# Attention with a sliding window and a 4-bit feed-forward: v split into fp16 halves ahead of its transpose, and another order in VectorE's slots

## The chip, the cores and the metric

One Trainium2 chip; the program runs on one of its cores. The metric is the device time of one execution in microseconds (us). PE is the matrix engine TensorE (PEld its weight loads), DVE is VectorE, ACT is ScalarE, POOL is GpSimd, SP is SyncE, which here only issues DMAs.

## The reference, cut to what matters

```
x: [32, 64, 512] fp32 (batch, channels, positions); ctx the same; 8 heads of 8 channels, window 16
q = Wq LN(x) + bq;  k = Wk ctx + bk;  v = Wv ctx + bv            (pointwise over channels)
dots[h,t,w] = q[h,:,t] . k[h,:,t-8+w] / sqrt(8);  attn = softmax over w
x1  = x + Wo (sum_w attn[h,t,w] v[h,:,t-8+w]) + bo
out = x1 + (LN(x1) @ W4 -> fp16) + bias                          (W4: 512x512, 4-bit, dequantised)
```

## The kernel before, in words

The 32 batches are taken in 8 steps of 4 batches. A step has 8 slots, and every engine runs its own program, written out slot by slot (`step` of each engine); the engines meet only through semaphores. The 512 positions are cut into 32 blocks of 16; a block sees 32 keys. Products are made precise by splitting each operand into an fp16 main part and an fp16 rest, three products per pair.

In slot s, with "cur" the running step, PE makes the scores of bank s+1 (24 matmuls, L1125), DVE takes row maxima of bank s (L843), PE subtracts them (L1135), ACT takes the exponential (L644) and lays the window mask into the bank again (L650). Later slots take the same blocks on: DVE sums rows and inverts (L849, L855; even slots), POOL normalises (L492), PE turns the probabilities (L1150), ACT writes their fp16 main part `pt` (L659), DVE the rest (L859, `rest_of_probs`, quarter s-5 of the step), PE multiplies with v (L1168, 24 matmuls, quarter s-6), ACT takes out (L670). The tail of one step so overlaps the head of the next. Beside this, each step carries the projections of the next step's q, k, v (PE, slots 2 to 5; L1088, L1096, L1105), the output projection (L1186, slots 5, 6) and the residual and its moments of the step before (slots 6, 7), and the feed-forward of the step two before (slots 0 to 2).

v goes this way: PE writes it to PSUM (`ps_m`, channel half by half). ACT adds the bias and writes fp32 `v32` (L627, slots 5, 6). DVE transposes 32x32 tiles of it (L826 `turn_v`, slots 6, 7) into `vt32`. ACT writes the fp16 main part (L636 `main_of_v`, slots 0, 2 of the next step), POOL the rest (L478 `rest_of_v`). DVE spreads both into `v_diag`, one instruction for each of 4 batches and each half of the blocks (L837 `v_diagonals`): part 0 (blocks 0 to 15) all four in slot 2; part 1 one each in slots 5 and 6, and two in slot 1 of the step after. A first batch of a part waits until the values of the step before that read this part are done (semaphore `valued`); for part 1 that is PE's quarter 7, which is in slot 5 of PE. The output projection into `ps_m` waits until the next step's v has left that bank (`v_out`, signalled by ACT).

The moments of x two steps ahead (L785 `moments_x`) stand in slot 5; SP loads that x in slot 2, and ACT normalises x of the next step (L540 `norm_x`) in slot 2. The last step ends after slot 4 in a hand-written order (`ending`).

Of the kernel before, what the change touches and what calls it, by code (L numbers as in the profile page):

```python
# [100 lines left out]
def build(nc, x, ctx_in, wq, bq, wk, bk, wv, bv, wo, bo, qweight, qzeros, scales, g_idx, bias, out):  # L101
# [4 lines left out]
    with ExitStack() as es:  # L106
# [23 lines left out]
        v32 = sb("v32", [P, 2, TP])  # L130
        vt32 = sb("vt32", [P, 2 * NU * KB])
        v_parts = sb("v_parts", [P, 2, 2 * NU * KB], F16)
        v_diag = sb("v_diag", [P, 2 * 2, NU, HH, NB, HD], F16)
# [404 lines left out]
        def _(act):  # L538
# [91 lines left out]
            def main_of_v(at, part):  # L630
                if part == 0:
                    act.wait_ge(vt_ready, at.after(2, 1))
                if at.k > 0:

# [681 lines left out]
```

## Time and profile before

| what | value |
|---|---|
| median of 3 runs | 341.56 us (339.91 to 343.05) |
| the profiled execution | 341.25 us, of which the profiled span 339.2 us |
| PE busy / DVE busy / ACT busy / POOL busy | 279.2 / 283.2 / 251.5 / 187.3 us |
| instructions of DVE / ACT / POOL | 476 / 492 / 146 |
| clock granted to PE, mean over the span | 0.935 of full |
| longest waits (engine idle, on whom) | POOL L478 on ACT L636 61.3; ACT L644 on PE L1135 52.2; PEld L1135 on DVE L843 34.0; DVE L859 on ACT L659 11.7 |

All rows below are of that one execution. The rows of stretches give from:to, length, then busy us (instructions) of PE, PEld, DVE, ACT and POOL, the clock granted to PE (PEclk), the busy share of the DMA engines and GB/s. A timeline row is: start in us from the start of the span, duration in us (of all instructions in the row, from first to last), engine, line, operation, output<-inputs, count; what stands in brackets is the idle time before it and what ended it. In a row of groups, after the bar: busy us in all, mean ns of one; then the engine's idle time before them. Idle time of an engine that is not behind costs nothing.

### The profile page before, as it was taken

What the parts mean: (1) busy time and instruction counts of PE and PEld (TensorE: products, weight loads), DVE (VectorE), ACT (ScalarE), POOL (GpSimd) and SP (SyncE); (2) the same over time, 40 slices, a digit from 0 to 9 for tenths busy, and PEclk for the clock granted to TensorE, in tenths of its full rate; (3) what the DMA queues carried; (4) which work ended last, traced back from release to release, by engine and by line L of the source; (5) the groups of instructions that cost most, each with busy time, mean ns of one, the idle gap of its engine ahead of it and who ended that gap; (6) DMA issues with size and microseconds to landing.
All of it is one profiled execution on the core that took longest, in us unless ns stands there. A gap on an engine that the chain in (4) does not pass through costs nothing.

```text
span 339.2 us, 9521 instructions
## 1 busy us (share of the span) xinstructions
PE 279.2 (82%) x3809; PEld 191.2 (56%) x3809; DVE 283.2 (84%) x476; ACT 251.5 (74%) x492; POOL 187.3 (55%) x146
## 2 busy tenths in 40 slices
PE   6945884879978997879799878799797988687884
PEld 2322544866666567556586467556655566475842
DVE  5689798778999799969997899868997599889565
ACT  4632685799599959978699969795896959474852
POOL 8710683467254785359546974567543954573310
PEclk9955599789999999999989999989997999899999
DMA  4885216722662176404751376116530446000303
GB/s 139 171 123 98 62 32 74 142 68 40 119 94 67 32 100 118 130 0 58 171 89 64 48 172 96 62 34 80 129 77 1 52 100 101 2 2 0 129 0 124
DMA packets 148551, 27.10 MB, mean 80 GB/s; under 512 B 135572, under 2 KB 139800, under 8 KB 148508
## 3 DMA queue, kind: packets, MB, share of 16 engines
q1 hardware_dynamic: 147644, 25.98, 39.2%
q10 hardware_dynamic: 864, 0.53, 0.8%
q8 instruction: 30, 0.49, 0.6%
q14 instruction: 13, 0.11, 0.1%
HBM read 13.91 MB, written 4.19 MB: 53 GB/s over the span
## 4 chain that ended last, share of the span: by engine, by line
PE 31%; DVE 27%; ACT 21%; issue 11%; SPq 4%; POOL 3%; DMA 2%; ACTq 0%; DVEq 0%; POOLq 0%
DVE v_diag L837 11%; ACT att L670 6%; PE ps_s L1125 5%; PE ps_m L1186 5%; PE ps_o L1168 4%; SPq L388 4%; DVE row_sum L849 4%; DVE row_max L843 3%; PE ps_s L1135 3%; PE ps_m L1105 3%; PE ps_t L1150 3%; PE ps_m L1096 2%; ACT pt L659 2%; ACT ps_s L650 2%; ACT v_parts L636 2%
## 5 line engine op out<-in xcount | busy, mean ns | idle before, releaser
L492 POOL TENSOR_TENSOR probs<-probs,inv_sum 128x1024 f32<-128x1024 f32 x32 | 61.2, 1913 | 33.9 <-DVE inv_sum L855 33.9
L644 ACT ACTIVATE probs<-ps_s 128x512 f32<-128x512 f32 x64 | 38.2, 598 | 52.2 <-PE ps_s L1135 52.2
L1168 PEld LDWEIGHTS ps_o<-pt,v_diag 128*128 128x128 f16 x1488 | 50.8, 99 | 37.8 <-issue 23.5
L478 POOL TENSOR_TENSOR v_parts<-vt,v_parts 128x1024 f16<-128x1024 f32 x16 | 35.0, 2189 | 61.3 <-ACT v_parts L636 61.3
L1125 PE MATMUL ps_s<-k_diag,q_diag 128*128 128x64 f16 x1536 | 61.4, 201 | 5.4 <-DMA k_diag<-k_parts 2.7
L1168 PE MATMUL ps_o<-pt,v_diag 128*128 128x64 f16 x1488 | 54.6, 195 | 13.0 <-ACT att L670 8.9
L1125 PEld LDWEIGHTS ps_s<-k_diag,q_diag 128*128 128x128 f16 x1536 | 59.2, 103 | 8.7 <-issue 4.6
L837 DVE TENSOR_SCALAR v_diag<-v_parts,batch_of_row 128x2048 f16<-128x2048 f16 x64 | 60.5, 986 | 1.5 <-PE ps_o L1168 1.5
L843 DVE TENSOR_REDUCE row_max<-ps_s 128x16 bf16<-128x512 f32 x64 | 42.3, 662 | 21.8 <-PE ps_s L1125 21.4
L859 DVE TENSOR_TENSOR pt<-ps_t,pt 128x512 f16<-128x512 f32 x62 | 42.2, 681 | 11.7 <-ACT pt L659 11.7
L1135 PE MATMUL ps_s<-row_max,minus_ident 128*128 128x512 bf16 x64 | 26.3, 411 | 26.9 <-DVE row_max L843 26.5
L670 ACT ACTIVATE att<-ps_o 32x256 f32<-32x256 f32 x124 | 46.0, 371 | 1.2
L1150 PE MATMUL ps_t<-ident,probs 128*128 128x128 f32 x248 | 39.2, 283 | 0.0
L659 ACT ACTIVATE pt<-ps_t 128x512 f16<-128x512 f32 x62 | 37.1, 599 | 2.4 <-PE ps_t L1150 1.7
L849 DVE TENSOR_REDUCE row_sum<-probs 128x32 f32<-128x1024 f32 x32 | 38.6, 1207 | 0.0
L650 ACT ACTIVATE ps_s<-window 128x512 f32<-128x512 f32 x62 | 37.6, 606 | 0.1
L1150 PEld LDWEIGHTS ps_t<-ident,probs 128*128 128x128 f32 x248 | 32.3, 146 | 4.0 <-issue 0.7
L1186 PE MATMUL ps_m<-att,wo_t 128*128 128x512 f32 x56 | 27.4, 614 | 1.0 <-ACT att L670 1.0
L1200 PE MATMUL ps_m<-w_ffn,x2t 128*128 128x512 f16 x112 | 26.5, 380 | 0.2
L1135 PEld LDWEIGHTS ps_s<-row_max,minus_ident 128*128 128x128 bf16 x64 | 6.3, 98 | 34.3 <-DVE row_max L843 34.0
L468 POOL TENSOR_TENSOR q_parts<-q,q_parts 128x512 f16<-128x512 f32 x14 | 16.6, 1187 | 15.8 <-ACT q_parts L606 15.8
L461 POOL TENSOR_TENSOR rstd<-mean_var,minus_half 128x2 f32<-128x2 f32 x15 | 14.1, 937 | 16.5 <-DVE mean_var L799 16.5
(132 smaller groups left out, 446.1 us busy)
## 6 DMA issues: line engine op xcount, KB each, us to landing
x_sb<-in_x SPq DMA_DIRECT2D x8, 512.0 KB, 3.3
c_sb<-in_ctx SPq DMA_DIRECT2D x8, 512.0 KB, 3.7
q_diag<-q_parts SPq DMA_DIRECT2D x128, 32.0 KB, 2.9
xr_sb<-in_x SPq DMA_DIRECT2D x8, 512.0 KB, 3.5
k_diag<-k_parts SPq DMA_DIRECT2D x28, 128.0 KB, 2.4
result<-x SPq DMA_DIRECT2D x14, 256.0 KB, 2.5
x<-in_L_ffn_qweight SPq DMA_DIRECT2D x4, 256.0 KB, 4.5
k_diag<-k_parts ACTq DMA_DIRECT2D x4, 128.0 KB, 4.6
```

Of the source, the lines that this page charges most:

```text
L492: pool.tensor_tensor(src, src, inv_sum[:, o % 2, :].unsqueeze(2).broadcast_to([P, CELLS, KB]), ALU.mult).then_inc(normed, 1)
L650: act.activation(ps_s[k % S_BANKS][:, :].rearrange("p (c w) -> p c w", w=KB), window[:, :].unsqueeze(1).broadcast_to([P, 16, KB]), ACT.Cop ...
L659: act.activation(pt_of(at, q)[:, 0, :, :], turn_bank(at, q)[:, :].rearrange("p (u c) -> p u c", c=P), ACT.Copy).then_inc(p_main, 1)
L670: op = act.activation(*of_head(at, o, h), ACT.Copy)
L837: op = dve.tensor_scalar(v_diag[:, :, blocks, :, b, :], src, batch_of_row[:, b:b + 1], None, ALU.mult)
L843: dve.tensor_reduce(row_max[:, k % S_BANKS, :], ps_s[k % S_BANKS][:, :].rearrange("p (c w) -> p c w", w=KB), AX.X, ALU.max).then_inc(maxed, 1)
L849: dve.tensor_reduce(row_sum[:, o % 2, :], probs[:, o, :, :, :].rearrange("p u b w -> p (u b) w"), AX.X, ALU.add).then_inc(summed, 1)
L1125: last = pe.matmul(bank[:, cell:cell + 2 * KB].rearrange("p (b w) -> p b w", b=2), q_diag[:, k // 4, (pr * 2 + qp) * NU // 2 + blk % (NU / ...
L1135: pe.matmul(ps_s[k % S_BANKS][:, :].rearrange("p (c w) -> p c w", w=KB), minus_ident[:, :], row_max[:, k % S_BANKS, :].unsqueeze(2).broadc ...
L1150: last = pe.transpose(turn_bank(at, q)[:, j * P:(j + 1) * P], probs[:, q // 2, 4 * (q % 2) + j, :, :].rearrange("p b w -> p (b w)"), ident ...
L1168: last = pe.matmul(value_banks(at, q // 2)[:, q % 2, cell:cell + 64], v_diag[:, vp * 2 + half, 4 * q + j, :, :, :] .rearrange("p h b c -> ...
L1186: last = pe.matmul(out_bank(at, pr)[:, quads[0] * 64:(quads[-1] + 1) * 64], wo_t[:, 2 * pr + half, :], att[at.par][:, some, half, :], star ...
```

## The change

- v is split where it leaves PSUM. ACT writes the fp16 main part straight from the bank, at every second fp16 of `v_pairs` (so that two channels lie beside each other as one 32-bit word), and DVE writes the fp16 rest from the bank in the same layout (new `rest_of_v`, two instructions a step, slots 5 and 6, written 128x512 fp16, read from PSUM fp32 and `v_pairs`).
- The transpose then moves 32-bit words of two channels, once for the main part (slot 7) and once for the rest (slot 1 of the next step), into `v_parts`, which now exists twice. `v32`, `vt32`, ACT's `main_of_v` and POOL's `rest_of_v` are gone. Weights and bias of v are loaded in the matching channel order (even channels, odd channels).
- The bank of v is free only after DVE's rest: PE's `bank_free` and the output projection wait for `v_rest` and not for `v_out`.
- `v_diagonals` makes two batches at a time: part 0 in slots 2 and 4, part 1 in slots 5 and 0. `moments_x` moves from slot 5 to 3, `norm_x` and the load of x from slot 2 to 0 (from step 1 on). `rest_of_probs` goes to the end of every slot.

The core of the diff: POOL's function that goes, ACT's slots and its copy out of the bank, then DVE's functions and slots.

```
-            def rest_of_v(at, part):
-                pool.wait_ge(v_main, at.after(2, part))
-                pool.tensor_tensor(half_of_blocks(v_parts[:, 1, :], part), half_of_blocks(vt32[:, :], part),
-                                   half_of_blocks(v_parts[:, 0, :], part), ALU.subtract).then_inc(v_rest, 1)
...
-                    if nxt and s == 2:
+                    if nxt and s == (0 if done else 2):
                         norm_x(at.shift(1))
-                    if cur and s in (0, 2):
-                        main_of_v(at, s // 2)
...
-                act.activation(v32[:, half, LEFT:LEFT + T], ps_m[half][:, :], ACT.Identity,
+                act.activation(v_pairs[:, 0, LEFT:LEFT + T, half], ps_m[half][:, :], ACT.Identity,
...
+            def rest_of_v(at, half):
+                dve.wait_ge(v_out, at.after(2, half))
+                dve.scalar_tensor_tensor(v_pairs[:, 1, LEFT:LEFT + T, half], ps_m[half][:, :],
+                                         bv_sb[:, half:half + 1], v_pairs[:, 0, LEFT:LEFT + T, half],
+                                         ALU.add, ALU.subtract).then_inc(v_rest, 1)
+            def turn_v(at, part):
+                dve.wait_ge(v_rest if part else v_out, at.after(2, 1))
+                keys = v_pairs[:, part, :, :].rearrange("p t e -> p (t e)").bitcast(I32)
                 src = bass.AP(keys.tensor, keys.offset, [keys.ap[0], [QB, NU], [1, KB]])
+                dst = v_parts[at.par][:, part, :].bitcast(I32).rearrange("p (u c) -> p u c", c=KB)
                 dve.transpose(dst, src).then_inc(vt_ready, 1)
...
-                    for st, q in lagged(s, REST_LAG, cur, done, at):
-                        rest_of_probs(st, q)
...
-                    if cur and s == 5 and at.k + 2 < STEPS:
+                    if cur and s == (3 if done else 5) and at.k + 2 < STEPS:
                         moments_x(at.shift(2))
+                    if cur and s == 5:
+                        v_diagonals(at, 1, range(0, 2))
+                    if nxt and s in (5, 6):
+                        rest_of_v(at.shift(1), s - 5)
+                    if done and s == 0:
+                        v_diagonals(at.shift(-1), 1, range(2, NB))
                     if done and s == 1:
-                        v_diagonals(at.shift(-1), 1, range(2, NB))
-                    if cur and s == 2:
-                        v_diagonals(at, 0, range(0, NB))
-                    if nxt and s == 6:
-                        turn_v(at.shift(1), 0)
+                        turn_v(at, 1)
+                    if cur and s in (2, 4):
+                        v_diagonals(at, 0, range(s - 2, s))
...
-                    if cur and s in (5, 6):
-                        v_diagonals(at, 1, range(s - 5, s - 4))
                     if nxt and s == 7:
-                        turn_v(at.shift(1), 1)
+                        turn_v(at.shift(1), 0)
                     for st, o in lagged_octet(s, SUM_LAG, cur, done, at):
                         invert(st, o)
+                    for st, q in lagged(s, REST_LAG, cur, done, at):
+                        rest_of_probs(st, q)
```

On DVE, from the maxima that open slot 0 of a middle step to slot 2, the program before reads (line numbers are the old file's; row_max are the maxima, pt the rest of the probabilities, row_sum the sums, x2t the rest for the feed-forward):

```order
L843 TENSOR_REDUCE row_max<-ps_s 128x16
L859 TENSOR_TENSOR pt<-ps_t,pt 128x512
L849 TENSOR_REDUCE row_sum<-probs 128x32
L855 RECIPROCAL inv_sum<-row_sum 128x32
L843 TENSOR_REDUCE row_max<-ps_s 128x16
L859 TENSOR_TENSOR pt<-ps_t,pt 128x512
L883 TENSOR_TENSOR x2t<-ps_m,x2t 128x512 x2
L837 TENSOR_SCALAR v_diag<-v_parts,batch_of_row 128x4x64x8 x2
L843 TENSOR_REDUCE row_max<-ps_s 128x16
L859 TENSOR_TENSOR pt<-ps_t,pt 128x512
L837 TENSOR_SCALAR v_diag<-v_parts,batch_of_row 128x4x64x8 x4
L849 TENSOR_REDUCE row_sum<-probs 128x32
```

The same place of the changed program, from just behind the maxima of slot 0 (its file's own line numbers; v_diag is L816, the transpose L805):

```order
L816 TENSOR_SCALAR v_diag<-v_parts,batch_of_row 128x2x128x8 x2
L828 TENSOR_REDUCE row_sum<-probs 128x32
L834 RECIPROCAL inv_sum<-row_sum 128x32
L838 TENSOR_TENSOR pt<-ps_t,pt 128x512
L822 TENSOR_REDUCE row_max<-ps_s 128x16
L862 TENSOR_TENSOR x2t<-ps_m,x2t 128x512 x2
L805 STREAM_TRANSPOSE v_parts<-v_pairs 128x1024
L838 TENSOR_TENSOR pt<-ps_t,pt 128x512
L822 TENSOR_REDUCE row_max<-ps_s 128x16
L816 TENSOR_SCALAR v_diag<-v_parts,batch_of_row 128x2x128x8 x2
L828 TENSOR_REDUCE row_sum<-probs 128x32
L834 RECIPROCAL inv_sum<-row_sum 128x32
```

Slot 0 gained two v_diag, slot 1 has a transpose in place of two v_diag, slot 2 has two v_diag in place of four, and pt stands last in each slot.

On DVE again, from behind the maxima of slot 5 into slot 6, before:

```order
L859 TENSOR_TENSOR pt<-ps_t,pt 128x512
L785 BN_STATS stats<-x_sb 128x6 x2
L794 MEMSET gate 128x1
L796 BN_AGGR mean_var<-stats 128x2 x2
L798 TENSOR_SCALAR mean_var<-mean_var 128x2
L799 TENSOR_SCALAR mean_var<-mean_var 128x2
L837 TENSOR_SCALAR v_diag<-v_parts,batch_of_row 128x4x64x8
L843 TENSOR_REDUCE row_max<-ps_s 128x16
L859 TENSOR_TENSOR pt<-ps_t,pt 128x512
L826 STREAM_TRANSPOSE vt<-v 128x1024
L872 SCALAR_TENSOR_TENSOR x<-ps_m,biases,xr_sb 128x512
L785 BN_STATS stats<-x 128x6
```

and after, from behind the two v_diag of slot 5 (the rows on v_pairs are the new `rest_of_v`):

```order
L795 SCALAR_TENSOR_TENSOR v_pairs<-ps_m,biases,v_pairs 128x512
L838 TENSOR_TENSOR pt<-ps_t,pt 128x512
L822 TENSOR_REDUCE row_max<-ps_s 128x16
L795 SCALAR_TENSOR_TENSOR v_pairs<-ps_m,biases,v_pairs 128x512
L851 SCALAR_TENSOR_TENSOR x<-ps_m,biases,xr_sb 128x512
L759 BN_STATS stats<-x 128x6
L828 TENSOR_REDUCE row_sum<-probs 128x32
L834 RECIPROCAL inv_sum<-row_sum 128x32
L838 TENSOR_TENSOR pt<-ps_t,pt 128x512
L822 TENSOR_REDUCE row_max<-ps_s 128x16
```

The moments of x left slot 5, the transpose left slot 6, and each of the two slots gained one `rest_of_v`, which waits for ACT's copy of the same bank.

## Rows read from the trace of the kernel before

**Rows 1.** Stretches of steps 2 to 6: length, busy of each engine (count), PEclk.
```profile
95.20:130.30 35.10, 31.63 (x472) 21.95 (x472) 31.15 (x53) 30.82 (x61) 24.02 (x19) 1.00 0.43 78
130.30:167.30 37.00, 31.46 (x472) 22.01 (x472) 33.03 (x53) 30.81 (x61) 23.43 (x19) 1.00 0.45 87
167.30:202.90 35.60, 32.68 (x472) 23.55 (x472) 30.99 (x53) 30.88 (x61) 23.44 (x19) 0.95 0.46 92
202.90:241.60 38.70, 32.96 (x472) 22.57 (x472) 33.35 (x53) 31.08 (x61) 23.15 (x19) 0.96 0.43 84
241.60:279.50 37.90, 32.90 (x472) 23.19 (x472) 31.11 (x46) 30.98 (x61) 22.28 (x17) 0.95 0.35 56
```
**Rows 2.** Groups of instructions by line, of DVE.
```profile
L837 DVE TENSOR_SCALAR v_diag<-v_parts,batch_of_row 128x2048 f16<-128x2048 f16 x64 | 60.5, 986 | 1.5 <-PE ps_o L1168 1.5
L859 DVE TENSOR_TENSOR pt<-ps_t,pt 128x512 f16<-128x512 f32 x62 | 42.2, 681 | 11.7 <-ACT pt L659 11.7
L826 DVE STREAM_TRANSPOSE vt<-v 128x1024 f32<-128x1024 f32 x16 | 19.7, 1234 | 0.0
L815 DVE SCALAR_TENSOR_TENSOR k_parts<-ps_m,biases,k_parts 128x512 f16<-128x512 f32 x1 | 0.8, 750 | 0.0
```
**Rows 3.** Groups of instructions by line, of ACT.
```profile
L636 ACT ACTIVATE v_parts<-vt 128x1024 f16<-128x1024 f32 x16 | 16.7, 1046 | 4.5 <-DVE vt L826 4.5
```
**Rows 4.** Groups of instructions by line, of POOL.
```profile
L478 POOL TENSOR_TENSOR v_parts<-vt,v_parts 128x1024 f16<-128x1024 f32 x16 | 35.0, 2189 | 61.3 <-ACT v_parts L636 61.3
```
**Rows 5.** Timeline of DVE: slot 2 of steps 4 and 7.
```profile
176.33 2.73 DVE L837 TENSOR_SCALAR v_diag<-v_parts,batch_of_row 128x2048 f16<-128x2048 f16 x4
...
288.40 4.60 DVE L837 TENSOR_SCALAR v_diag<-v_parts,batch_of_row 128x2048 f16<-128x2048 f16 x4
```
**Rows 6.** Timeline of POOL and PE beside the second of them.
```profile
288.97 2.17 POOL L478 TENSOR_TENSOR v_parts<-vt,v_parts 128x1024 f16<-128x1024 f32 x1 [2.89 <-ACT v_parts L636]
...
295.12 0.61 PE L1135 MATMUL ps_s<-row_max,minus_ident 128*128 128x512 bf16 x1 [3.13 <-DVE row_max L843]
```
**Rows 7.** Timeline of DVE: a residual, then maxima of slots 7, 1, 2.
```profile
195.15 0.71 DVE L872 SCALAR_TENSOR_TENSOR x<-ps_m,biases,xr_sb 128x512 f32<-128x512 f32 x1
...
198.72 0.63 DVE L843 TENSOR_REDUCE row_max<-ps_s 128x16 bf16<-128x512 f32 x1
...
205.62 0.63 DVE L843 TENSOR_REDUCE row_max<-ps_s 128x16 bf16<-128x512 f32 x1
...
208.63 2.09 DVE L837 TENSOR_SCALAR v_diag<-v_parts,batch_of_row 128x2048 f16<-128x2048 f16 x2
210.65 0.68 DVE L843 TENSOR_REDUCE row_max<-ps_s 128x16 bf16<-128x512 f32 x1
```
**Rows 8.** Timeline of PE in step 4: slots 2 to 7 begin at L1135.
```profile
176.42 0.38 PE L1135 MATMUL ps_s<-row_max,minus_ident 128*128 128x512 bf16 x1
...
181.18 0.39 PE L1135 MATMUL ps_s<-row_max,minus_ident 128*128 128x512 bf16 x1
...
187.53 1.12 PE L1096 MATMUL ps_m<-c_sb,wk_t 128*128 128x512 f32 x2 [0.97 <-ACT k_parts L620]
...
190.31 0.38 PE L1135 MATMUL ps_s<-row_max,minus_ident 128*128 128x512 bf16 x1
...
192.78 1.98 PE L1186 MATMUL ps_m<-att,wo_t 128*128 128x512 f32 x4
...
199.40 0.39 PE L1135 MATMUL ps_s<-row_max,minus_ident 128*128 128x512 bf16 x1
```
**Rows 9.** Timeline of POOL and ACT around slot 5 of step 4.
```profile
188.67 1.92 POOL L492 TENSOR_TENSOR probs<-probs,inv_sum 128x1024 f32<-128x1024 f32 x1
190.54 1.16 POOL L473 TENSOR_TENSOR k_parts<-k,k_parts 128x512 f16<-128x512 f32 x1
...
193.77 0.68 ACT L627 ACTIVATE v<-ps_m,biases 128x512 f32<-128x512 f32 x1
```
**Rows 10.** Timeline of DVE in step 0, while POOL ran its first L478.
```profile
24.21 2.52 DVE L915 TENSOR_TENSOR x<-x,shift_i 128x512 int32<-128x512 int32 x1
```

More of the change, by code:

```diff
@@ L129, in build @@
         q_diag = sb("q_diag", [P, 2, PAIRS * 2 * NU // 2, H, QB], F16)
[L130 to L133, printed above, removed]
+        v_pairs = sb("v_pairs", [P, 2, TP, 2], F16)
+        v_parts = [sb(f"v_parts{i}", [P, 2, 2 * NU * KB], F16) for i in range(2)]
+        v_diag = sb("v_diag", [P, 2, NU, H, NB, HD], F16)
         row_max = sb("row_max", [P, S_BANKS, 16], BF16)
@@ L240, in build @@
         vt_ready = sem("vt_ready")
-        v_main = sem("v_main")
         v_rest = sem("v_rest")
@@ L394, in step @@
                 for s in range(SLOTS):
-                    if nxt and more and s == 2:
+                    if nxt and more and s == (0 if at.k else 2):
                         load_x(at.shift(2))
@@ L419, in _ @@
                 sp.dma_start(w_rows[half * 64:half * 64 + 64, 2, :],
-                             wv[half * 32:half * 32 + 32, :].unsqueeze(0).broadcast_to([2, 32, C])
+                             wv.rearrange("(j e) c -> e j c", e=2)[half].unsqueeze(0).broadcast_to([2, 32, C])
                              ).then_inc(weights_in[2], 16)
@@ L429, in _ @@
                 sp.dma_start(words[c], rows).then_inc(words_in, 16)
-            for half in range(2):
-                sp.dma_start(bv_sb[:, half:half + 1], bv[half * 32:half * 32 + 32].unsqueeze(1).unsqueeze(0)
-                             .broadcast_to([NB, 32, 1])).then_inc(bv_in, 16)
+            sp.dma_start(bv_sb, bv.rearrange("(j e) -> j e", e=2).unsqueeze(0).broadcast_to([NB, 32, 2])
+                         ).then_inc(bv_in, 16)
             spread_q(Step(0, 0), 0)
@@ L552, in norm_x1 @@
                     act.wait_ge(last_rstd, 2 * (pr + 1))
-                    act.wait_ge(v_rest, at.after(2, 1))
+                    act.wait_ge(v_diag_ready, at.shift(-1).after(2, 1))
                 else:
@@ L626, in v_half_out @@
                 act.wait_ge(vt_ready, at.before(2))
-                act.activation(v32[:, half, LEFT:LEFT + T], ps_m[half][:, :], ACT.Identity,
+                act.activation(v_pairs[:, 0, LEFT:LEFT + T, half], ps_m[half][:, :], ACT.Identity,
                                bias=bv_sb[:, half:half + 1]).then_inc(v_out, 1)
[L630 to L633, printed above, removed]
-                    act.wait_ge(v_diag_ready, at.shift(-1).after(2, part))
-                act.activation(half_of_blocks(v_parts[:, 0, :], part), half_of_blocks(vt32[:, :], part),
-                               ACT.Copy).then_inc(v_main, 1)
             def exp_bank(at, k):
@@ L830, in v_diagonals @@
                 if batches[0] == 0:
-                    dve.wait_ge(v_rest, at.after(2, part))
+                    dve.wait_ge(vt_ready, at.after(2, 1))
                     dve.wait_ge(valued, at.before(8) - (4 if part == 0 and at.k else 0))
                 blocks = slice(part * NU // 2, (part + 1) * NU // 2)
-                src = v_parts[:, :, :].rearrange("p a (f u h c) -> p (a f) u h c", f=2, h=HH, c=HD)[:, :, blocks]
+                src = v_parts[at.par][:, :, :].rearrange("p a (u h c) -> p a u h c", h=H, c=HD)[:, :, blocks]
                 for b in batches:
@@ L1032, in _ @@
             dequantise(0)
+            rest_of_v(first, 0)
+            rest_of_v(first, 1)
             turn_v(first, 0)
@@ L1077, in bank_free @@
                 if at.k > 0:
-                    pe.wait_ge(v_out, at.shift(-1).after(2, pr))
+                    pe.wait_ge(v_rest, at.shift(-1).after(2, pr))
                 if at.k > 2:
@@ L1168, in values @@
                             last = pe.matmul(value_banks(at, q // 2)[:, q % 2, cell:cell + 64],
-                                             v_diag[:, vp * 2 + half, 4 * q + j, :, :, :]
+                                             v_diag[:, vp, 4 * q + j, half * HH:(half + 1) * HH, :, :]
                                              .rearrange("p h b c -> p (h b c)"),
@@ L1180, in project_out @@
                 elif nxt:
-                    pe.wait_ge(v_out, at.shift(2).after(2, pr))
+                    pe.wait_ge(v_rest, at.shift(2).after(2, pr))
                 else:
```

16 lines of the change are left out of this document (3 added, 13 removed).

## The prediction

> **What bounds the kernel now.** I read the stretches per step first. Steps 2 to 6 last 35.1, 37.0, 35.6, 38.7 and 37.9 us, 184.3 in all, and PE, DVE and ACT are each busy for 31 to 33 of them [rows 1]. No engine is full, all three are near, so the bound is a chain that changes engine. Two more things are to be seen there. Step 3 has the full clock and is yet 1.9 longer than step 2, and its DVE is busy 1.9 longer with the same 53 instructions. And the last three steps have a mean clock of 0.95 or 0.96, some 1.6 us of full-clock time each.
>
> The groups and the timeline of DVE say what the 1.9 are. A v_diag costs 986 ns in the mean [rows 2], but four in a row take 2.73 us in step 4 and 4.60 in step 7 [rows 5]: 1.87 more for the same work, while POOL computes v's rest from 288.97 to 291.14 [rows 6]. The slow form stands in slot 2 of steps 3, 5, 6 and 7. Behind it PE waited 3.13 us for the maxima of slot 3 [rows 6].
>
> Last the timelines of step 4, to see who leads where. DVE begins the maxima of slot 7 at 198.72, those of slot 1 at 205.62 and of slot 2 at 210.65: 11.9 us in which DVE leads [rows 7]. PE begins slot 2 at 176.42, slot 3 at 181.18, slot 5 at 190.31 and slot 7 at 199.40; these 4.8 + 18.2 us it works almost without a gap, the one of 0.97 being a wait for ACT's k [rows 8]. A step is thus DVE from slot 7 to 2, then DVE or PE in slot 2, then PE to slot 7.
>
> **The change part by part.**
>
> *Removed.* Per step two copies of 1.05 us on ACT [rows 3] and two subtractions of 2.19 us on POOL [rows 4]. Neither engine ends the step, so their own time counts little: ACT's relief lies ahead of k and I give it 0.4 of the 0.97 us gap. What counts is that POOL no longer runs beside the v_diag of slot 2. That returns 1.87 us in each of steps 3, 5 and 6.
>
> *Added on DVE.* Two `rest_of_v` per step. The nearest row is the same operation from PSUM to contiguous fp16, 0.75 us [rows 2]; I take 0.67, since rows overlap. Below, 0.67 is the floor; above, reading and writing every second fp16 might double it, 1.3. The two transposes keep 1024 words of 32 bits, so 1.2 each as before [rows 2].
>
> *Slots 7, 0, 1.* Slot 7 keeps its work. Slot 0 gains two v_diag, 1.3 us. Slot 1 loses two, which took 2.09 [rows 7], and gains a transpose, 1.2; with pt last, the half microsecond in which DVE waited there for ACT should go too. So 11.9 becomes 11.9 + 1.3 - 2.0 + 1.2 = 12.4, or 11.9 if those waits go.
>
> *Slot 2.* DVE has two v_diag less there, so PE leads and the slot takes PE's 4.8. Before, an undisturbed DVE needed 0.7 more than PE. That 0.7 is what pays for the 0 to 0.5 above.
>
> *Slots 3 to 7.* PE's 18.2 stay, less the 0.4. Now DVE must be in time for it twice. In slot 5 the v_diag of part 1 wait for PE's quarter 7, which ends where slot 5 of PE begins; 1.3 for two v_diag and 0.7 for `rest_of_v` bring the bank's release to 2.1 us after that point, and PE wants it 2.5 after (192.78 against 190.31) [rows 8]. In slot 6 ACT's second copy of v starts 3.5 after that point and takes 0.7 [rows 9]; then comes the rest, 0.7. From the residual (195.15) to the maxima of slot 7 (198.72) DVE took 3.6, with one v_diag that goes (0.7) and without the pt that comes (0.6): 3.5 [rows 7]. That puts these maxima 8.4 after PE's slot 5. PE's slot 7 comes 9.1 after it, and 0.7 lie between maxima and L1135: it wants them at 8.4. Both just fit. Queued behind these two waits are pt of quarter 0 and the residual, whose readers come later. For a POOL operation that meets the v_diag of slot 5 I add 0.4 (0 to 0.9): POOL was busy from 188.67 to 191.70 there [rows 9]. The v_diag of slot 4 can meet POOL as well, but DVE has some 2 us of slack there. `moments_x` in slot 3 lies in the same slack; its DMA is issued two slots earlier as well, so nothing waits for it.
>
> The Trainium skill, page "SBUF — State Buffer", section "SBUF: two separate sides", states that VectorE in its two-port modes and GpSimd take the shared port pair by an exclusive lock for a whole instruction, and the other is blocked. The 1.87 us above agree with it. It speaks against a free slot 5.
>
> *Sum.* An undisturbed step, from slot 7 to slot 7: 12.0 + 4.8 + 18.0 = 34.8. With a clock of 0.955, of which about 0.9 us falls on PE's part, 35.7. Two steps at 34.8 and three at 35.7 are 176.7, against 184.3: **7.6 us** less. Bounds of the undisturbed step: 34.1 (all waits go) and 35.9 (0.5 more on DVE, 0.9 in slot 5).
>
> *Step 0.* A DVE operation took 2.52 beside POOL's first rest of v [rows 10]; I take 1.8 off, by the 1.87 above. DVE gains two `rest_of_v`, 1.3, ahead of the first maxima, and loses two v_diag in slot 2, 1.3; POOL's 2.2 [rows 4] no longer stand ahead of its normalising and q's rest. On the path to step 1 that is 0.5 + 1.3 and part of the 2.1; I take **2.3**, between 0.5 and 3.5.
>
> *Last step and end.* Slot 2 loses 1.87 and two v_diag (1.3), slot 0 gains 1.3, slot 1 loses 0.8: 2.7 less, within PE's wait of 3.13 [rows 6]. Slot 4 gets its v_diag beside POOL's outputs and may give back 0.9: **1.8**, between 0.5 and 2.7. Step 1 I leave as it is.
>
> The profiled execution took 341.25 us (span 339.2 and 2.05 around it), 0.3 below the median of the runs. 341.25 - 7.6 - 2.3 - 1.8 = **329.5**.
>
> **The rivals.**
>
> *Port in slot 5, every step.* The two v_diag start when POOL has k's rest next in line, wait to its end, and the release of the bank comes at 1.4 + 1.3 + 0.7 = 3.4 after PE's slot 5, 0.9 late. For it: POOL's rows are back to back there [rows 9]. Against: only one of the two usually loses. Steps of 35.9 and 36.8 are 182.2, 2.1 less than before; with half of both ends, 341.25 - 2.1 - 2.0 = 337. The milder form, half the slots, gives 334.
>
> *The 16-bit stride costs double.* Each `rest_of_v` takes 1.3 and ACT's copy a half more: slot 5's release is 0.3 late and the way to slot 7 1.0 longer, about 1.2 per step, 6 of the 7.6, and 1.3 of step 0: 337 to 338. No row shows such a stride. Page "SBUF — State Buffer" of the Trainium skill, section "Door 1: The DMA port swizzle", says that a stride is free while accesses still fall twice into a line of 16 bytes; by that the price stays at 0.67 and the sum at 329.5.
>
> *More than forecast.* DVE stood idle for 11.7 us before pt, waiting for ACT [rows 2]. If half of it lay on the path and goes, and both ends pay fully, steps are 34.1 and 35.0: 173.2, 11.1 less, and 5 at the ends: 325.
>
> *Slower.* v_diag of slot 5 loses the port to the normalising and then to k's rest, 1.9 + 1.2 [rows 9]: release at 5.1, PE 2.6 late. It decides from 2.0 us per step in steps 1 to 6 on, which eats the 11.7; at 2.6 the time is 345. Against it: before, a v_diag waited for one POOL operation, not two.
>
> *PE's clock.* A kernel with less idle PE may see it lowered once more. What such a fall costs is 0.05 of 35 us, 1.7, by the two clocks of step 3 and 4 [rows 1]; it is inside the range.
>
> **How the numbers follow.** Forecast 0.50; port or stride 0.27 (334 to 338); more than forecast 0.15; slower or equal 0.08. The likeliest gives 329.5. The range 322 to 338 leaves out the slower case and the tails. A measurement of this kernel tells about 1% from no change, 338.1 being the border: faster 0.85, same 0.10, slower 0.05.
>
> **What would show it.** Right: v_diag at 0.70 to 0.75 us in slots 0, 2 and 4, none at 2.6; POOL busy about 152 us, ACT about 235; middle steps near 35; PE's L1186 without a wait for DVE. Wrong: `rest_of_v` over 1 us; L1186 waiting for it; a v_diag of 2 us in slot 5 of every step; maxima of slot 7 later than 9 us after PE's slot 5; a mean clock below 0.93.

## The result, and the profile after

| | before | changed |
|---|---|---|
| median of 4 runs, same chip | 341.48 us (339.91 to 343.05) | 332.93 us (332.63 to 332.98) |
| profiled execution (span) | 341.25 (339.2) | 332.63 (330.8) |
| busy PE / DVE / ACT / POOL | 279.2 / 283.2 / 251.5 / 187.3 | 272.6 / 280.6 / 238.3 / 153.5 |
| clock granted to PE, mean | 0.935 | 0.948 |

The ratio is 0.9748 (0.9703 to 0.9793): faster by 2.5%. The forecast was 329.5, the range 322 to 338. The kernel before spreads over 3 us here and the changed one over 0.4; that turned out to matter. On a second chip the changed kernel took 332.91 and the one before 336.76 (333.86 to 338.12), ratio 0.9898 (0.983 to 0.9966). The changed time is the same to 0.02 us, and the kernel before is what moved. The ratios leave out the runs that are more than 1.5% above the fastest of their kernel, and with them the longest times of the kernel before.

The page after, first the busy time, then the granted clock in 40 slices:

```profile
span 330.8 us, 9489 instructions
...
PE 272.6 (82%) x3809; PEld 187.8 (57%) x3809; DVE 280.6 (85%) x492; ACT 238.3 (72%) x476; POOL 153.5 (46%) x130
...
PEclk9975697999979999999999997999999999979899
```

The groups by line, of DVE, ACT, PE and POOL. L816 answers to L837 of [rows 2], L838 to L859, L805 to the transpose L826; L795 is the new `rest_of_v`, and L612 is ACT's copy out of the bank, 0.68 in [rows 9].

```profile
L816 DVE TENSOR_SCALAR v_diag<-v_parts,batch_of_row 128x2048 f16<-128x2048 f16 x64 | 55.1, 901 | 17.1 <-PE ps_o L1151 17.0
L838 DVE TENSOR_TENSOR pt<-ps_t,pt 128x512 f16<-128x512 f32 x62 | 40.2, 649 | 1.9 <-ACT pt L635 1.9
L805 DVE STREAM_TRANSPOSE v_parts<-v_pairs 128x1024 int32<-128x1024 int32 x16 | 19.7, 1234 | 0.0
L795 DVE SCALAR_TENSOR_TENSOR v_pairs<-ps_m,biases,v_pairs 128x512 f16<-128x512 f32 x16 | 12.3, 778 | 0.0
L612 ACT ACTIVATE v_pairs<-ps_m,biases 128x512 f16<-128x512 f32 x16 | 13.5, 853 | 3.3 <-PE ps_m L1088 3.3
L1151 PE MATMUL ps_o<-pt,v_diag 128*128 128x64 f16 x1488 | 56.1, 196 | 27.5 <-DVE pt L838 19.3
L1169 PE MATMUL ps_m<-att,wo_t 128*128 128x512 f32 x56 | 27.2, 611 | 6.5 <-DVE v_pairs L795 6.5
L479 POOL TENSOR_TENSOR probs<-probs,inv_sum 128x1024 f32<-128x1024 f32 x32 | 61.2, 1913 | 100.2 <-DVE inv_sum L834 100.2
```

The stride costs `rest_of_v` next to nothing: 0.778 against 0.750 for the contiguous form. The transposes did not change. A v_diag costs 901 ns in the mean instead of 986, but not the 700 to 750 that I wanted: some still run against POOL. And two new waits stand in the last column: PE's values wait for pt, 19.3 us, and the output projection for `rest_of_v`, 6.5.

Stretches of steps 2 to 6 of the changed kernel, which answer to [rows 1]:

```profile
91.47:127.45 35.98, 32.24 (x472) 23.12 (x472) 31.50 (x55) 29.29 (x59) 19.05 (x16) 0.95 0.42 76
127.45:163.01 35.56, 30.95 (x472) 21.49 (x472) 31.50 (x56) 29.15 (x59) 19.07 (x16) 1.00 0.46 90
163.01:198.56 35.55, 30.95 (x472) 21.49 (x472) 31.50 (x55) 29.14 (x59) 19.07 (x16) 1.00 0.47 91
198.56:234.54 35.98, 32.22 (x472) 23.02 (x472) 31.55 (x56) 29.39 (x59) 19.07 (x16) 0.95 0.46 90
234.54:271.00 36.46, 30.95 (x472) 21.49 (x472) 30.73 (x49) 29.16 (x59) 18.39 (x14) 1.00 0.37 59
```

They last 179.5 instead of 184.3. Steps 2 to 5 are now alike, 35.56 with the full clock and 35.98 with a mean of 0.95: the dip costs 0.42, not the 0.9 that I had put on it. Step 6 takes 36.46 with the full clock, 0.9 more; the reason stands below.

Where the difference of the spans, 8.4 us, comes from (stretches from maxima of slot 0 to maxima of slot 0):

| part | before | after | difference | forecast |
|---|---|---|---|---|
| to step 1 (start and step 0) | 60.52 | 58.19 | -2.3 | -2.3 |
| step 1 | 34.73 | 33.28 | -1.45 | 0 |
| steps 2 to 6 | 184.3 | 179.5 | -4.8 | -7.6 |
| last step and end | 59.7 | 59.8 | +0.1 | -1.8 |

Now slots 4 to 7 of step 4, where the miss of the middle steps is to be seen. DVE:

```profile
185.63 2.33 DVE L816 TENSOR_SCALAR v_diag<-v_parts,batch_of_row 128x2048 f16<-128x2048 f16 x2 [2.98 <-PE ps_o L1151]
187.87 0.78 DVE L795 SCALAR_TENSOR_TENSOR v_pairs<-ps_m,biases,v_pairs 128x512 f16<-128x512 f32 x1
188.55 0.67 DVE L838 TENSOR_TENSOR pt<-ps_t,pt 128x512 f16<-128x512 f32 x1
189.15 0.68 DVE L822 TENSOR_REDUCE row_max<-ps_s 128x16 bf16<-128x512 f32 x1
...
197.99 0.65 DVE L838 TENSOR_TENSOR pt<-ps_t,pt 128x512 f16<-128x512 f32 x1
```

POOL beside it:

```profile
185.59 1.16 POOL L465 TENSOR_TENSOR k_parts<-k,k_parts 128x512 f16<-128x512 f32 x1
```

and PE (L1118 is L1135 of [rows 8], L1169 is L1186):

```profile
185.35 0.38 PE L1118 MATMUL ps_s<-row_max,minus_ident 128*128 128x512 bf16 x1
188.80 1.96 PE L1169 MATMUL ps_m<-att,wo_t 128*128 128x512 f32 x4 [0.92 <-DVE v_pairs L795]
195.15 0.38 PE L1118 MATMUL ps_s<-row_max,minus_ident 128*128 128x512 bf16 x1
198.70 1.46 PE L1151 MATMUL ps_o<-pt,v_diag 128*128 128x64 f16 x24 [2.04 <-DVE pt L838]
```

DVE stood idle 2.98 us for PE's quarter 7, and k's rest on POOL had begun 0.04 us before the two v_diag could: they took 2.33 instead of 1.40. `rest_of_v` ended 3.3 after PE's slot 5 and PE wanted the bank at 2.5: 0.92 late, and 0.92 or 0.93 in each of steps 1 to 5. In step 6 it is twice that, as there each of the two v_diag meets a POOL operation, first k's rest and then an output (DVE, then PE):

```profile
257.16 3.23 DVE L816 TENSOR_SCALAR v_diag<-v_parts,batch_of_row 128x2048 f16<-128x2048 f16 x2 [2.98 <-PE ps_o L1151]
```
```profile
261.23 1.95 PE L1169 MATMUL ps_m<-att,wo_t 128*128 128x512 f32 x4 [1.82 <-DVE v_pairs L795]
```

The late release is the mechanism of the rival "port in slot 5, every step". From PE's slot 5 to its slot 7 it is 9.8 us, where the forecast had 9.1. At 198.70 the values of the next step wait 2.04 for a pt that stands last in DVE's slot. Which of the two costs what, the waits alone don't say.

### The profile page after: what moved, and what is told of

It reads as the page before. It is cut to its first block, busy times and chain, and to the rows that moved or that the text cites. A ratio compares the mean times of both kernels' runs of the same rounds, so it can differ in the third digit from the quotient of the medians.

```text
span 330.8 us, 9489 instructions
## 1 busy us (share of the span) xinstructions
PE 272.6 (82%) x3809; PEld 187.8 (57%) x3809; DVE 280.6 (85%) x492; ACT 238.3 (72%) x476; POOL 153.5 (46%) x130
## 4 chain that ended last, share of the span: by engine, by line
PE 40%; DVE 36%; ACT 13%; issue 9%; POOL 1%; DVEq 0%; POOLq 0%; ACTq 0%
DVE v_diag L816 8%; PE ps_o L1151 8%; PE ps_m L1183 7%; PE ps_s L1108 5%; DVE row_sum L828 5%; PE ps_m L1169 4%; ACT att L646 4%; PE ps_t L1133 3%; DVE pt L838 3%; DVE row_max L822 3%; DVE v_parts L805 3%; DVE x L851 3%; PE ps_m L1071 3%; PE ps_m L1079 2%; PE ps_m L1088 2%
## 5 line engine op out<-in xcount | busy, mean ns | idle before, releaser
L1151 PE MATMUL ps_o<-pt,v_diag 128*128 128x64 f16 x1488 | 56.1, 196 | 27.5 <-DVE pt L838 19.3
L816 DVE TENSOR_SCALAR v_diag<-v_parts,batch_of_row 128x2048 f16<-128x2048 f16 x64 | 55.1, 901 | 17.1 <-PE ps_o L1151 17.0
L1108 PE MATMUL ps_s<-k_diag,q_diag 128*128 128x64 f16 x1536 | 60.1, 199 | 3.1 <-DMA q_diag<-q_parts 3.1
L1108 PEld LDWEIGHTS ps_s<-k_diag,q_diag 128*128 128x128 f16 x1536 | 58.3, 102 | 6.1 <-issue 5.3
L822 DVE TENSOR_REDUCE row_max<-ps_s 128x16 bf16<-128x512 f32 x64 | 43.4, 677 | 8.5 <-PE ps_s L1108 8.3
L838 DVE TENSOR_TENSOR pt<-ps_t,pt 128x512 f16<-128x512 f32 x62 | 40.2, 649 | 1.9 <-ACT pt L635 1.9
L1169 PE MATMUL ps_m<-att,wo_t 128*128 128x512 f32 x56 | 27.2, 611 | 6.5 <-DVE v_pairs L795 6.5
L1118 PE MATMUL ps_s<-row_max,minus_ident 128*128 128x512 bf16 x64 | 26.0, 406 | 6.1 <-DVE row_max L822 5.9
L1169 PEld LDWEIGHTS ps_m<-att,wo_t 128*128 128x128 f32 x56 | 9.6, 190 | 18.9 <-issue 9.8
L1079 PE MATMUL ps_m<-c_sb,wk_t 128*128 128x512 f32 x30 | 16.0, 617 | 4.9 <-ACT k_parts L605 4.9
```

The source lines that it names most:

```text
L816: op = dve.tensor_scalar(v_diag[:, :, blocks, :, b, :], src, batch_of_row[:, b:b + 1], None, ALU.mult)
L822: dve.tensor_reduce(row_max[:, k % S_BANKS, :], ps_s[k % S_BANKS][:, :].rearrange("p (c w) -> p c w", w=KB), AX.X, ALU.max).then_inc(maxed, 1)
L838: dve.tensor_tensor(pt_of(at, q)[:, 1, :, :], turn_bank(at, q)[:, :].rearrange("p (u c) -> p u c", c=P), pt_of(at, q)[:, 0, :, :], ALU.sub ...
L1108: last = pe.matmul(bank[:, cell:cell + 2 * KB].rearrange("p (b w) -> p b w", b=2), q_diag[:, k // 4, (pr * 2 + qp) * NU // 2 + blk % (NU / ...
L1151: last = pe.matmul(value_banks(at, q // 2)[:, q % 2, cell:cell + 64], v_diag[:, vp, 4 * q + j, half * HH:(half + 1) * HH, :, :] .rearrange ...
L1169: last = pe.matmul(out_bank(at, pr)[:, quads[0] * 64:(quads[-1] + 1) * 64], wo_t[:, 2 * pr + half, :], att[at.par][:, some, half, :], star ...
```

## The experiments

Two theories stand against each other in the expectations. A is the prediction's own view: the gain is the port that POOL gives back, the miss is the late release of v's bank in slot 5, and the place of pt is harmless. B says that pt at the end of a slot holds up PE's values at the head of the next one, on the path. All comparisons of times go by medians of 4 or 5 runs; those of steps go by the profiled executions. "Clean step" is one of steps 2 to 5 at the full clock. The changed kernel ran with the second group of kernels (332.91), those of the first and third are set against that number.

**1. rest_of_v ahead of the two v_diag of slot 5.** The changed kernel with:

```
-                    if cur and s == 5:
-                        v_diagonals(at, 1, range(0, 2))
                     if nxt and s in (5, 6):
                         rest_of_v(at.shift(1), s - 5)
+                    if cur and s == 5:
+                        v_diagonals(at, 1, range(0, 2))
```

> The changed kernel with one swap: in slot 5 rest_of_v stands ahead of the two v_diag. Theory A (in slot 5 the v_diag wait for PE's quarter 7 and then for POOL's port, and rest_of_v, for which PE's output projection waits, is queued behind them): the wait of the output projection for v_pairs (6.5 us) goes, the maxima of slots 6 and 7 come 0 to 0.8 us earlier, middle steps 35.1 in place of 35.55, the whole 330.3 (329 to 332). Theory B (what the change failed to bring was lost because pt stands last and PE's values wait for it): 332.9, nothing changes, as the pt stays where it is.

328.91 us (327.99 to 329.64), 4.0 under the changed kernel; against the kernel before 0.9799 (0.9726 to 0.9871). A had put 329 to 332 on it, B no change. Clean steps 35.07 instead of 35.56. DVE in slot 5 of step 4, then PE:

```profile
183.60 0.80 DVE L795 SCALAR_TENSOR_TENSOR v_pairs<-ps_m,biases,v_pairs 128x512 f16<-128x512 f32 x1 [2.24 <-ACT v_pairs L612]
184.29 1.41 DVE L816 TENSOR_SCALAR v_diag<-v_parts,batch_of_row 128x2048 f16<-128x2048 f16 x2
```
```profile
183.03 0.38 PE L1118 MATMUL ps_s<-row_max,minus_ident 128*128 128x512 bf16 x1
185.51 1.98 PE L1169 MATMUL ps_m<-att,wo_t 128*128 128x512 f32 x4
```

The release is early, L1169 begins 2.5 after PE's slot 5 as the prediction wanted, and the v_diag start at 184.29, when k's rest on POOL (183.25 to 184.42 there) is at its end, and take 1.41. The late release costs 0.5 per step. But PE's wait for pt is as long as ever, 21.6 us in all.

**2. The remainder of the probabilities back behind the maxima.** The changed kernel with `rest_of_probs` where it stood before, nothing else:

```
                         maxima(at, s)
+                    for st, q in lagged(s, REST_LAG, cur, done, at):
+                        rest_of_probs(st, q)
...
                         invert(st, o)
-                    for st, q in lagged(s, REST_LAG, cur, done, at):
-                        rest_of_probs(st, q)
```

> The changed kernel with rest_of_probs back behind the maxima of each slot. Theory A: PE's wait for pt (19.3 us) goes, but it lay beside DVE's own work, and DVE's wait for ACT's pt (11.7 us before the change, 1.9 after) comes back in part: 333 to 336. Theory B: PE's wait was on the path in slots 6 to 1, so the time falls to 327 to 330.

328.14 us (327.91 to 329.74), 4.8 under the changed kernel; 0.9778 (0.9692 to 0.9863). A's numbers missed, B's held. The profile is of the slowest of its five runs (329.74). Its waits:

```profile
PE ps_o L1151 <- ACT att L646: 11.5, 10, 2.2
...
DVE pt L838 <- ACT pt L635: 7.3, 9, 1.5
...
PE ps_m L1169 <- DVE v_pairs L795: 6.6, 6, 1.9
```

PE's wait for pt is gone from its rows, DVE waits 7.3 us for ACT instead of 1.9, and yet the kernel is faster. The late release is untouched (6.6). Clean steps are 34.9, so pt's place costs 0.6 per step.

But it does not cost them where B says. In a clean step PE's waits for pt were at the head of slots 0 and 1 (2.04 and 0.84), and these slots take 3.97 and 3.93 us from maxima to maxima with them and 4.0 and 3.9 without: DVE leads there, and PE's wait lies beside its work. The 0.6 is DVE's own. The residual and the maxima of the next slot 0, in the changed kernel:

```profile
190.85 0.75 DVE L851 SCALAR_TENSOR_TENSOR x<-ps_m,biases,xr_sb 128x512 f32<-128x512 f32 x1 [0.33 <-issue]
...
198.56 0.68 DVE L822 TENSOR_REDUCE row_max<-ps_s 128x16 bf16<-128x512 f32 x1
```

and here, with the v_diag of slot 5 ahead of them:

```profile
184.19 2.32 DVE L816 TENSOR_SCALAR v_diag<-v_parts,batch_of_row 128x2048 f16<-128x2048 f16 x2 [1.24 <-PE ps_o L1151]
...
189.40 0.75 DVE L851 SCALAR_TENSOR_TENSOR x<-ps_m,biases,xr_sb 128x512 f32<-128x512 f32 x1 [0.32 <-issue]
...
196.54 0.65 DVE L822 TENSOR_REDUCE row_max<-ps_s 128x16 bf16<-128x512 f32 x1
```

Up to the residual, counted from PE's slot 5, both take 5.5. From it to the maxima of slot 0 DVE works without a gap, 7.71 us in the changed kernel and 7.14 here: one pt of 0.6 fewer stands in this stretch. It has moved ahead of the v_diag of slot 5, into the time in which DVE waits for PE's quarter 7 (1.24 idle instead of 2.98). Experiment 1 shortens the other stretch, 5.0 instead of 5.5 from PE's slot 5 to the residual, and leaves this one at 7.70.

**3. The other way of v alone, in the old slots.** The changed kernel's functions, with DVE's, ACT's and SP's slots of the kernel before (part 0 all in slot 2, part 1 in slots 5, 6 and 1, the transposes in 6 and 7, moments in 5, pt early):

```
-                    if cur and s == 5:
-                        v_diagonals(at, 1, range(0, 2))
...
                     if done and s == 1:
-                        turn_v(at, 1)
-                    if cur and s in (2, 4):
-                        v_diagonals(at, 0, range(s - 2, s))
+                        v_diagonals(at.shift(-1), 1, range(2, NB))
+                    if cur and s == 2:
+                        v_diagonals(at, 0, range(0, NB))
```

> Only the new way of v (split at the bank, transposes of 32-bit words, two v_parts); pt, v_diag, moments, norm_x and the load of x stand in the slots of the kernel before, the transposes in slots 6 and 7. Theory A: the 1.9 us of slot 2 and the start's gain come, but DVE carries 1.4 us more in its fullest slots 5 and 6: 336 (334 to 339), so that evening out brings some 3. Theory C (the gain is the order of the slots, not the split): 341 or more.

329.11 us (328.64 to 330.82), 0.9815 (0.9738 to 0.9893); the numbers of both theories missed. Without the "evening out" the change is 3.8 us faster than with it. Every v_diag x4 of slot 2 takes 2.73, a v_diag 797 ns in the mean, and clean steps are 35.03. That is hardly less than the 35.10 of a step before whose slot 2 was quick [rows 1].

**4. The kernel before with POOL's rest of v cut to 2 of 512 columns**, from step 1 on (the later steps then leave out v's rest):

```
+                n = NU // 2 * KB if at.k == 0 else 2
-                pool.tensor_tensor(half_of_blocks(v_parts[:, 1, :], part), half_of_blocks(vt32[:, :], part),
-                                   half_of_blocks(v_parts[:, 0, :], part), ALU.subtract).then_inc(v_rest, 1)
+                pool.tensor_tensor(half_of_blocks(v_parts[:, 1, :], part)[:, :, 0:n],
+                                   half_of_blocks(vt32[:, :], part)[:, :, 0:n],
+                                   half_of_blocks(v_parts[:, 0, :], part)[:, :, 0:n], ALU.subtract).then_inc(v_rest, 1)
```

> The kernel before, in which POOL computes v's rest in full only for step 0; afterwards it writes 2 of 1024 columns per instruction (this leaves out part of the computation: the rests of v of later steps). Theory A (POOL's v rest takes the port from v_diag): v_diag of slot 2 never above 2.8 us for four, steps 3, 5, 6 and the last 1.9 shorter each: 333.5 (332 to 335.5). Theory C: POOL's subtraction was hidden: 340 to 341.5.

329.86 us (329.43 to 330.76), 0.9832 (0.976 to 0.9904): more than A had expected. This one cut gives as much as the whole change and more. Its group of v_diag and its step 2:

```profile
L839 DVE TENSOR_SCALAR v_diag<-v_parts,batch_of_row 128x2048 f16<-128x2048 f16 x64 | 48.9, 806 | 1.4 <-PE ps_o L1170 1.4
```
```profile
94.50:129.20 34.70, 31.63 (x478) 21.95 (x476) 30.30 (x53) 30.65 (x61) 19.65 (x19) 1.00 0.44 78
```

A clean step is 34.70 against 35.10: POOL's rest also cost 0.4 in steps where slot 2 was quick. The trace shows where. In the kernel before the subtraction of slot 0 pushes POOL's normalising to 207.60, so that it meets the two v_diag of slot 1, which take 2.09 [rows 7]; without it they take 1.41 (POOL before, then DVE here):

```profile
207.60 1.91 POOL L492 TENSOR_TENSOR probs<-probs,inv_sum 128x1024 f32<-128x1024 f32 x1
```
```profile
170.76 1.41 DVE L839 TENSOR_SCALAR v_diag<-v_parts,batch_of_row 128x2048 f16<-128x2048 f16 x2
```

**5. POOL's subtraction put back beside the new way.** Kernel 3 with a subtraction of the same shape and types on scratch tiles in POOL's slots 0 and 2, released as `rest_of_v` was; nobody reads its result:

```
+                    if cur and s in (0, 2):
+                        idle_subtraction(at, s)
```

> The split-only kernel (329.1) with the POOL subtraction put back as an operation of the same size on scratch tiles whose result nobody reads, at the two places of a step where it ran before (behind x2 in slot 0, behind xn in slot 2). Theory A (it is the port, not the data): v_diag of slot 2 again 4.6 us for four in most steps, the time 335 to 340. Theory E (the gain of taking it off POOL was that others no longer waited for its result): 329 to 331.

348.67 us (348.49 to 349.43), 1.037 (1.0298 to 1.0442); A had put 335 to 340 on it, so its direction held and its number did not. DVE and POOL in slot 2 of step 4:

```profile
183.90 4.60 DVE L837 TENSOR_SCALAR v_diag<-v_parts,batch_of_row 128x2048 f16<-128x2048 f16 x4
```
```profile
185.15 2.14 POOL L483 TENSOR_TENSOR idle_c<-idle_a,idle_b 128x1024 f16<-128x1024 f32 x1 [3.58 <-ACT xn L546]
```

4.60 again instead of 2.73, now in every step from 1 on; steps of 37.3 to 38.4 instead of 35.0. So it is POOL's instruction, and no data that it shares with DVE, that stretches the v_diag. The clean steps are 2.3 longer, 1.87 in slot 2 and 0.42 in slot 1, where the two v_diag take 1.83 instead of 1.41. Some of the excess is only the clearing of the scratch tiles: the first maxima come 3.5 us later.

**6. The kernel before, profiled twice more.** Unchanged, one execution each.

> The kernel before, another profiled look. Its times spread from 333 to 343 us where every other kernel here stays within 1 us. Theory A (in each slot 2 it is a race whether POOL's subtraction starts before the fourth v_diag; each one lost costs 1.87): the time is 331 to 332 plus 1.87 for each slot 2 with four v_diag at 4.6 us; with four such slots 341, with one 334. Theory F (the spread is the clock's): the number of such slots is 4 whatever the time.

> The same kernel before, a second look, for the same two theories as the first.

339.24 and 333.19 us. Slot 2 of step 3 in the first profile of before (DVE, then POOL), and in the last one (DVE, then POOL):

```profile
139.25 4.64 DVE L837 TENSOR_SCALAR v_diag<-v_parts,batch_of_row 128x2048 f16<-128x2048 f16 x4
```
```profile
141.21 2.13 POOL L478 TENSOR_TENSOR v_parts<-vt,v_parts 128x1024 f16<-128x1024 f32 x1 [4.30 <-ACT v_parts L636]
```
```profile
139.25 2.73 DVE L837 TENSOR_SCALAR v_diag<-v_parts,batch_of_row 128x2048 f16<-128x2048 f16 x4
```
```profile
141.22 2.75 POOL L478 TENSOR_TENSOR v_parts<-vt,v_parts 128x1024 f16<-128x1024 f32 x1 [4.30 <-ACT v_parts L636]
```

The same program, the same start, POOL 10 ns later: here POOL waits (2.75 instead of 2.13), there DVE (4.64 instead of 2.73). The three profiles have 13 such meetings in slots 2 of steps 2 to 6. Where POOL starts 1.96 us behind the first v_diag, DVE waits (4 of 4); at 1.98 POOL waits (4 of 4); at 1.97 POOL in four and DVE in one. In the last step POOL starts 0.57 or 0.58 behind, and DVE waits in all three.

The profile of front had four slots 2 of 4.6 us and took 341.25, the next one three and 339.24, the last one only that of the last step and 333.19. At 1.87 each the first two agree (339.4); for one the sum gives 335.6, and the rest, 2.4, goes with a higher clock in that run (0.954 against 0.935), which I did not take apart. The kernel before spreads from 333.4 to 346.3 over 25 runs (median 338.7); that a good part of it is this race is what these three profiles suggest, the other runs have none. A lucky run of it is as fast as the changed kernel.

**7. ACT's copies put back.** Kernel 3 with two copies of 1024 elements between scratch tiles, in ACT's slots 0 and 2, as `main_of_v` had:

```
+                    if cur and s in (0, 2):
...
+                        act.activation(idle_b[:, :], idle_a[:, :], ACT.Copy)
```

> The split-only kernel (329.1) with ACT's two copies of 1024 columns put back in slots 0 and 2, as copies between scratch tiles that nobody reads. Theory A (ACT's relief is worth at most the 0.4 us a step that the prediction gave it): 329 to 332. Theory G (that the split costs DVE 1.4 us a step and yet is no slower than the version with POOL's rest left out, 329.9, is paid by ACT): 334 to 337.

334.32 us (333.21 to 335.73), 0.9891 (0.9814 to 0.9969); clean steps 35.97 instead of 35.03. Of the 2.1 us of ACT (16 copies, 1046 ns each) per step 0.94 show in the step, more than twice the 0.4 of the prediction.

**8. The last step with all of part 0 in slot 2.** The changed kernel, in the last step alone:

```
-                    if cur and s in (2, 4):
+                    if cur and s in (2, 4) and not is_last(at):
                         v_diagonals(at, 0, range(s - 2, s))
+                    if cur and s == 2 and is_last(at):
+                        v_diagonals(at, 0, range(0, NB))
```

> The changed kernel, but in the last step the four v_diag of part 0 all stand in slot 2 again. Theory A (in the last step slot 4 has them beside POOL's four output operations, 2.91 us for two, and nothing of q, k, v hides it): from the maxima of slot 0 of the last step to the end 57.5 to 58.5 us in place of 59.8, the whole 331 to 331.7. Theory D (the end is as long as PE's last feed-forward makes it): no change.

330.59 us (330.46 to 330.69) against 332.91 (332.54 to 333.41). In the changed kernel (DVE, then POOL) the two v_diag of slot 4 met POOL's outputs; here four take what they need:

```profile
285.54 2.91 DVE L816 TENSOR_SCALAR v_diag<-v_parts,batch_of_row 128x2048 f16<-128x2048 f16 x2
```
```profile
286.29 1.60 POOL L472 TENSOR_TENSOR ff<-ff,bias_sb 128x512 f16<-128x512 f16 x1
```
```profile
279.08 2.72 DVE L816 TENSOR_SCALAR v_diag<-v_parts,batch_of_row 128x2048 f16<-128x2048 f16 x4
```

The end is 57.6 instead of 59.8, as expected; the time is 0.4 below the range that A had put on it.

**9. Edits 1, 2 and 8 together.**

> Three edits on the changed kernel together: pt behind the maxima, rest_of_v ahead of the two v_diag in slot 5, and the last step's part 0 in slot 2. If the gains of the single runs are of different places (4.0, 4.8 and 1.5) and half of each adds: 325 to 327. If they are one and the same slack: 328 to 329.

**322.53 us** (322.38 to 322.69), 0.959 (0.9511 to 0.9668) of the kernel before; 0.969 of the changed kernel on the same chip. It is better than expected. Alone the edits brought 4.0, 4.8 and 2.3, 11.1 in sum; together 10.4. Its step 4 and the longest wait of PE that is left:

```profile
159.40:193.60 34.20, 31.11 (x478) 21.88 (x475) 31.01 (x55) 29.08 (x59) 19.23 (x17) 1.00 0.50 96
```
```profile
PE ps_s L1120 <- DVE row_max L822: 20.8, 22, 2.1
```

PE now waits for maxima above all, and DVE is busy 31.0 of 34.2.

**10. The same with the moments of x back in slot 5.**

```
-                    if cur and s == (3 if done else 5) and at.k + 2 < STEPS:
+                    if cur and s == 5 and at.k + 2 < STEPS:
                         moments_x(at.shift(2))
```

> The kernel of the three edits (322.5) with moments_x back in slot 5, ahead of rest_of_v. Theory A (DVE waits in slot 5 for ACT's copy of v anyway, 11.6 us in all, and slot 3 has slack): 322 to 324, so the move of the moments in the change brought nothing by itself. Theory H (DVE in slots 3 to 5 is tight): 325 or more.

323.87 us (323.80 to 324.89), 0.9582 (0.9539 to 0.9626); clean steps 34.56 instead of 34.20. Moving the moments is worth 1.3 us in all. What the other moves (v_diag to slots 0 and 4, the transposes, `norm_x` and the load of x) give one by one was not run.

**11. The changed kernel once more**, beside 5, 8 and 9:

> The changed kernel as it is, on the same chip as the three beside it: 332.9 (331.5 to 334) by every theory. If it came out near 329, the differences to the earlier runs would be the chip's and not the kernels'.

332.91 us (332.54 to 333.41), steps and waits as in the first profile.

## Why the prediction was right, and where not

The time lies 3.4 above the forecast and inside the range. By steps:

- *The bound, and the 1.87 us.* Held. No slot 2 with v_diag is slow any more, and 3, 4 and 5 show cause and size: POOL's instruction taken away, 2.73; put back, 4.60. What the Trainium skill says in "SBUF — State Buffer", "SBUF: two separate sides", that one of the two engines holds the shared port for a whole instruction, agrees with this and with POOL's 2.75 in the lucky run. What I did not see: from one profile I took four collisions for a property of the kernel. Only that of the last step is one; the three of steps 3, 5 and 6 are drawn anew in each execution (3, 2 and 0 in three profiles). The 5.6 us that I took off for those three hold for the one profile from which the sum starts.
- *The step that failed.* pt last in each slot at no cost: "Queued behind these two waits are pt of quarter 0 and the residual, whose readers come later". The readers may come later, but DVE's own next work does not. Once DVE has the residual it leads without a gap to the maxima of slot 0, and with pt last there is one pt more in this stretch, while DVE stands idle for 2.98 ahead of the v_diag of slot 5. Experiment 2: 0.6 us per step, 4.8 in all. The wait that goes (DVE for ACT, 11.7) was not worth this, and the one that comes (PE for DVE, 19.3) is not the price, as in the middle steps it lies beside DVE's work.
- *Slot 5.* The two v_diag and `rest_of_v` were to release the bank at 2.1, PE wanted it at 2.5: "both just fit". They don't: 3.3, of which 0.28 is the start after PE's quarter and 0.93 the port. I had added 0.4 for it and named 0.9 as the bound; the bound came true in steps 1 to 5, and step 6 went beyond it (1.82 late). A wait of the output projection was one of the named signs of being wrong, and it came. The late release costs 0.5 per step (experiment 1), so this rival's mechanism held and its 337 did not, since it had given the rest of the gain away.
- *Slots 7, 0, 1.* 12.0 was the sum, 12.3 were measured with the lower clock (194.30 to 206.60) and 12.2 in a clean step.
- *ACT's relief.* 0.4 forecast, 0.94 by experiment 7. It hid part of the two misses above.
- *The steps in sum.* 35.56 clean instead of 34.8, and 0.9 more in step 6; against that two dips of the clock at 0.42 instead of three at 0.9. 4.8 us instead of 7.6. A clean step of kernel 3 agrees with a sum of the terms, of which the last is an estimate: 35.10 - 0.94 (ACT) - 0.4 (POOL) + 1.3 (two `rest_of_v` at some 0.67 between neighbours) = 35.06, and 35.03 was seen. So the new way of v gains next to nothing in a clean step; what it gains are the collisions and step 0 (34.04 in kernel 3 against 36.92), and room that the other order of slots can use.
- *Step 0.* 2.3, as forecast, but the terms are not. To the maxima of slot 2 I had 0.5, and it is 1.34 (32.30 instead of 33.64): the operation of 2.52 takes 0.67, and the two `rest_of_v` put the first maxima off by 0.53 and not by 1.3, since DVE had waited for PE there. Behind them I had 1.8, and it is 1.0. That the sum fits is luck.
- *Step 1*, left at zero, gave 1.45. It comes with the order of the slots: kernel 3 has 34.62 there, the kernel before 34.73. With pt early (experiment 2) it takes 34.06 instead of 33.28, so in this one step the late pt is a gain. I had not worked it out.
- *End.* 1.8 forecast, -0.1 found. To the maxima of slot 3 the last step gained 3.5 (forecast 2.7) and in slot 3 another 1.0, but slot 4 went from 2.72 to 5.49 us, for which I had given back 0.9, and from the maxima of slot 5 to the end the changed kernel takes 40.4 instead of 38.6. In its last 30.7 us the granted clock is 0.94, in the last 29.6 of the kernel before 1.00. Experiment 8 brings 2.3 back, 1.0 of it up to the maxima of slot 5. Why the rest of the end is longer was not taken apart.
- *The stride.* This rival fell on DVE (0.778 against 0.750). The Trainium skill's rule in "SBUF — State Buffer", "Door 1: The DMA port swizzle", that such a stride is free, nearly held there. For ACT's copy it did not: written at every second fp16 it takes 0.853 instead of 0.68 to 0.70, a fifth to a quarter more, and the measurement decides. No `rest_of_v` of the changed kernel waited for that copy.
- *Slower*, and *more than forecast* as the change stands: not seen. Two POOL operations in one slot did meet the v_diag, as that rival feared, but only in slot 5 of step 6 and slot 4 of the last step, and others than it had named.

## What to carry to other kernels

Before an operation goes to the end of an engine's slot, ask on which side of that engine's own idle time it comes to stand: behind it, the operation lengthens the stretch in which the engine leads, whoever reads it. And a long row among the waits is not a price: PE's waits for pt in the middle steps lay beside DVE's work, while the 0.6 of one pt was on the path. When two engines share a port, the order in which they arrive within some 10 ns can decide 1.9 us, so take a second profile of the kernel before and count the collisions before they go into a sum. And test each part of a combined change alone: here the half meant to even out VectorE's slots cost 3.8 us of what the other half had won, and three small edits took 10.4 off the changed kernel, 6.6 below the first half alone.

## What the runs showed of the hardware

- A v_diag of 0.7 us on VectorE that meets a GpSimd instruction takes up to 1.9 us longer (four of them 4.64 instead of 2.73). Which of the two is held turned with 20 ns of GpSimd's start in 13 meetings, 1.96 us behind VectorE's first or 1.98; the other way round GpSimd's took 0.62 longer (2.75 against 2.13).
- A transpose of 128x1024 words takes 1234 ns, as int32 pairs of fp16 as well as in fp32 [rows 2].
- ScalarE writing fp16 from PSUM at every second place takes 853 ns for 512 columns, against 698 for contiguous fp32; VectorE's comparable operation takes 778 against 750.
